# Second graph convolution and expert gating of 28 of 32 units moved into the slice-attention loop

### What is the reference?

```python
x = x + _L0_gnn_ref(_layernorm(x), adj, ...)          # normalised adjacency convolution
x = x + _L0_ffn_ref(_layernorm(x), ...)               # graph attention over 524288 edges picks 2 of 4 experts
#   inside: out = sum over experts e of g_e * (gelu(x @ W1[e] + b1[e]) @ W2[e] + b2[e])
x = x + _L1_gnn_ref(_layernorm(x), adj, W, bias, a)   # out = adj @ (x @ W) + bias; prelu
x = x + _L1_ffn_ref(_layernorm(x), ...)               # slice attention: softmax over 64 slices, state space scan, out_w
#   inside the scan: y = y + x_og * repeat(x_og @ fcD_w.T + Dp, P);  yg = y * silu(z)
```

### What was edited?

`second_stage` becomes `lead_stage` and handles the first four units only. The other 28 are done inside `slice_stage`: while unit n is in the slice loop, the convolution of unit n+4 is finished and the gating of unit n+5 is done, at fixed places between the instructions that were there. The result goes through HBM and is read back when its turn comes. The loop of the slice stage now holds eight units. The second bias of the experts is no longer turned and multiplied with the gates: a matmul of a row of ones with the row of all four biases starts each share's accumulation in the first stage. The turned adjacency that the first stage makes is stored to HBM and read back turned. The scan's skip term changes its form: it was spread over features by four matmuls and multiplied with the input, and is now put on the diagonal of the scan matrix by GpSimd and added on VectorE, so that `y` comes out of PSUM complete.

```diff
+                            sp.wait_ge(adjT_ready, u + 1)
+                            sp.dma_start(turned_rows[u], adjT[:, :, :]).then_inc(adjT_stored, 16)
...
+                        nc.tensor.matmul(share_ps[:, j % 2].rearrange("p e f -> p (e f)"), ones_row[:, :], b2_row[:, :],
+                                         start=True, stop=False, skip_group_check=True)
                         for k in range(HB):
                             last = nc.tensor.matmul(share_ps[:, j % 2, k // HID], hid[:, k, j * P:(j + 1) * P],
-                                                    w2_sb[:, k // HID, k % HID], start=(k % HID == 0),
-                                                    stop=(k % HID == HID - 1))
+                                                    w2_sb[:, k // HID, k % HID], start=False,
+                                                    stop=(k % HID == HID - 1), skip_group_check=True)
...
+                            wait_for(act, adjT_stored, 16 * new)
                             nc.scalar.copy(adjT[:, :, :], turn_ps[:, :, :]).then_inc(adjT_ready, 1)
...
-                def turn(q, u):
-                    before(pe, gateT_ready, q, u, 1)
-                    before(pe, gate_kept, q, u, 0)
-                    nc.tensor.transpose(gateT_ps[0:QE, 0:P], gate[:, u].rearrange("p j e -> p (j e)"),
-                                        ident[:, :]).then_inc(gateT_in_psum, 1)
-                    slot_ready(pe, adj_loaded, q, u)
-                    before(pe, adjT_ready, q, u, 2)
-                    for j in range(QUAD):
-                        last = nc.tensor.transpose(adjT_ps[:, u % 2, j], adj_sb[:, u, j], ident[:, :])
-                    last.then_inc(adjT_in_psum, 1)
-                    before(pe, gateT_ready, q, u, 0)
-                    before(pe, mixed_ready, q, u, 1)
-                    for j in range(QUAD):
-                        last = nc.tensor.matmul(bias_ps[:, j], gateT[:, u], b2_sb[:, j], start=True, stop=True)
-                    last.then_inc(bias_in_psum, 1)
+                pe.wait_ge(weights_loaded, 16 * 3)
 
                 def aggregate(q, u):
...
-                sweep(pe, units, [(0, turn), (1, aggregate), (2, project)])
+                sweep(pe, units, [(1, aggregate), (2, project)])
...
-            pairs = units // 2
+            turns = units // TURN
             start(0, 0)
-            with eng.Fori(0, pairs - 1) as q:
-                for u in range(2):
-                    unit(q, u, (q + u, 1 - u))
-            for u in range(2):
-                unit(pairs - 1, u, (pairs - 1, 1) if u == 0 else None)
+            with eng.Fori(0, turns - 1) as q:
+                for u in range(TURN):
+                    unit(q, u, (q + (u + 1) // TURN, (u + 1) % TURN), True, True)
+            for u in range(TURN):
+                n = (turns - 1) * TURN + u
+                unit(turns - 1, u, (turns - 1, u + 1) if u + 1 < TURN else None, n < more, n + 1 < more)
...
+                    done(pool, "skip_ready", q, u)
+                    for pr in range(PAIRS):
+                        nc.gpsimd.tensor_tensor(
+                            skip_part[:, pr], same[:, :].unsqueeze(1).to_broadcast([P, H, G]),
+                            skip[:, pr].unsqueeze(2).to_broadcast([P, H, G]),
+                            ALU.mult).then_inc(s["skip_part_ready"], 1)
+                    if convolved:
+                        done(pool, "g_done", q, u)
+                        pool.sem_inc(s["ready"], 1)
+                        pool.dma_start(x3_rows[q * TURN + (u + LEAD)], g_xo[:, :, :]).then_inc(g_stored, 16)
...
+                    done(pe, "xT_ready", q, u)
+                    for pr in range(PAIRS):
+                        for k in range(C):
+                            last = mm(bank[3][:, pr * H:(pr + 1) * H], xT[:, k, pr * P:(pr + 1) * P], skip_w[:, k],
+                                      start=(k == 0), stop=(k == C - 1))
+                    last.then_inc(s["skip_in_psum"], 1)
+                    if convolved:
+                        done(pe, "g_xs_ready", q, u)
+                        done(pe, "gram_taken", q, u)
+                        pe.wait_ge(g_adjT_loaded, q * (TURN * 16) + (u + 1) * 16)
+                        for j in range(QUAD):
+                            last = mm(turned_bank[:, j * P:(j + 1) * P], g_xs[:, j], g_adjT[:, j], start=True, stop=True)
+                        last.then_inc(s["g_yT_in_psum"], 1)
                     z_half(1)
 
-                    done(pe, "xT_ready", q, u)
+                    if convolved:
+                        done(pe, "g_yT_ready", q, u)
+                        done(pe, "skip_ready", q, u)
+                        for j in range(QUAD):
+                            last = mm(bank[3][:, j * P:(j + 1) * P], g_yT[:, j], g_w[:, :], start=True, stop=True)
+                        last.then_inc(s["g_sum_in_psum"], 1)
+                    if following:
+                        turn_x(*following)
...
-                    for k in range(C):
-                        last = mm(bank[3][0:H, 0:T], skip_w[:, k], xT[:, k, :], start=(k == 0), stop=(k == C - 1))
-                    last.then_inc(s["skip8_in_psum"], 1)
-                    if following:
-                        turn_x(*following)
-                    done(pe, "skip8_ready", q, u)
-                    done(pe, "zT_ready", q, u)
-                    for c in range(C):
-                        last = mm(block_of(4, c), spread[:, c], skip8[:, :], start=True, stop=True)
-                    last.then_inc(s["skip_in_psum"], 1)
-
-                    if following:
+                    if following:
+                        done(pe, "zT_ready", q, u)
                         done(pe, "xnT_ready", *following)
+                        logits(*following, 0)
+                        logits(*following, 1)
+                    if convolved:
+                        done(pe, "g_sum_taken", q, u)
...
+                        done(act, "g_scaled", q, u)
+                        for j in range(QUAD):
+                            last = nc.scalar.activation(g_xs[:, j], mixed[:, u % 2, j], ACT.Identity,
+                                                        scale=g_inv[:, j:j + 1], bias=g_offset[:, j:j + 1])
+                        last.then_inc(s["g_xs_ready"], 1)
...
+                        if k == 0 and convolved:
+                            done(act, "g_yT_in_psum", q, u)
+                            nc.scalar.copy(g_yT[:, :, :], turned_bank[:, :]).then_inc(s["g_yT_ready"], 1)
                     last.then_inc(s["zT_ready"], 1)
+                    if following:
+                        keep_xnT(*following)
...
+                def gate(i, parity, j):
+                    if j == 0:
+                        gate_steps.unit(i)
+                        dve.wait_ge(g_x_loaded, i * 16 + 16)
+                        dve.wait_ge(s["g_gate_kept"], i + 1)
+                    dve.wait_ge(share_loaded[j], i * 16 + 16)
+                    for e in range(EXPERTS):
+                        last = stt(out=mixed[:, parity, j], in0=share[:, j, e], scalar=g_gate[:, j, e:e + 1],
+                                   in1=mixed[:, parity, j] if e else g_x[:, j], op0=ALU.mult, op1=ALU.add)
+                        if e < EXPERTS - 1:
+                            gate_steps.link(last)
+                    last.then_inc(s["mixed_ready"], 1)
+
+                def measure_mixed(i, parity):
+                    dve.wait_ge(s["mixed_ready"], i * QUAD + QUAD)
+                    for j in range(QUAD):
+                        last = nc.vector.bn_stats(g_stats[:, j], mixed[:, parity, j])
+                    gate_steps.link(last)
+                    merge_statistics(nc, gate_steps, g_stats[:, :], g_mean[:, :], g_var[:, :], g_halves[:, :])
+                    ts(g_var[:, :], g_var[:, :], LN_EPS, None, ALU.add).then_inc(s["g_root_asked"], 1)
+                    gate_steps.end()
...
+                    done(dve, "skip_in_psum", q, u)
+                    tt(skip[:, :, :], bank[3][:, 0:PAIRS * H].rearrange("p (a h) -> p a h", a=PAIRS), skip_b[:, :, :],
+                       ALU.add).then_inc(s["skip_ready"], 1)
                     if following:
                         normalize(*following)
-                    done(dve, "skip8_in_psum", q, u)
-                    ts(skip8[:, :], bank[3][0:H, 0:T], skip_b[:, 0:1], None, ALU.add).then_inc(s["skip8_ready"], 1)
+                    for pr in range(PAIRS):
+                        done(dve, "skip_part_ready", q, u, pr + 1, PAIRS)
+                        last = tt(scan_f[:, pr], scan_f[:, pr], skip_part[:, pr], ALU.add)
+                    link(last)
+                    if convolved:
+                        done(dve, "g_sum_in_psum", q, u)
+                        tt(g_sum[:, :, :], bank[3][:, :].rearrange("p (j f) -> p j f", j=QUAD),
+                           g_bias[:, :].unsqueeze(1).to_broadcast([P, QUAD, P]), ALU.add).then_inc(s["g_sum_taken"], 1)
```

(173 more changed lines are left out.)

145 lines of the change are left out of this document (76 added, 69 removed).

### What does the profiler show before the change?

The page is one execution under the profiler, slowest core; times in us unless marked ns, Lnnn a source line. Parts: engine busy times, 40 slices in busy tenths (PEclk is TensorE's granted clock), DMA queues, the critical chain, the costliest instruction groups (busy, mean ns, idle before and its releaser), DMA issues. The chain is left out here.

```text
span 5367.6 us, 76686 instructions
## 1 busy us (share of the span) xinstructions
PE 3220.2 (60%) x24286; PEld 2576.5 (48%) x24286; DVE 4011.6 (75%) x10307; ACT 1632.0 (30%) x3061; POOL 1280.8 (24%) x1369
## 2 busy tenths in 40 slices
PE   4667777732222222222213433899999999999998
PEld 3555555521222222222213333677777777777777
DVE  8999999986777777777776774676676776666765
ACT  3444555521111111111111111343433434333433
POOL 0000000005777777777720000000010000010000
PEclk9888999865555555555555566999999999999999
DMA  2111111110111111111104442000000000000000
GB/s 82 57 51 55 57 57 57 53 62 9 11 11 11 11 11 11 11 11 11 11 4 152 135 125 61 16 13 13 19 13 13 13 13 13 18 14 13 13 13 9
DMA packets 260410, 179.40 MB, mean 33 GB/s; under 512 B 83668, under 2 KB 220032, under 8 KB 259864
## 3 DMA queue, kind: packets, MB, share of 16 engines
q1 hardware_dynamic: 216856, 139.85, 8.7%
q0 software_dynamic: 43264, 35.74, 3.9%
HBM read 110.97 MB, written 64.50 MB: 33 GB/s over the span
## 5 line engine op out<-in xcount | busy, mean ns | idle before, releaser
L1026 POOL DMA_INDIRECT att_rows<-table,att_edges x1152 | 1090.3, 946 | 398.0 <-issue 351.5
L1062 PE MATMUL att_sums_ps<-att_msg_parts,att_hot 128*128 128x60 bf16 x1152 | 81.0, 235 | 864.1 <-DVE att_msg_parts L1212 864.1
L1062 PEld LDWEIGHTS att_sums_ps<-att_msg_parts,att_hot 128*128 128x128 bf16 x1152 | 61.8, 125 | 875.8 <-DVE att_msg_parts L1212 875.8
L384 PE MATMUL one_share_ps<-one_w,one_hid 128*128 128x128 f32 x2048 | 321.8, 324 | 215.9 <-ACT one_share L491 188.2
L384 PEld LDWEIGHTS one_share_ps<-one_w,one_hid 128*128 128x128 f32 x2048 | 301.6, 235 | 252.9 <-ACT one_share L491 198.9
L1886 POOL DMA_DIRECT2D out<-hy_xo x32 | 25.5, 796 | 1547.2 <-DVE hy_xo L2406 1506.5
L1151 DVE TENSOR_TENSOR att_hot<-att_const_ps,att_near_f 128x2304 bf16<-128x2304 f32 x129 | 329.9, 2558 | 4.4
L1074 ACT COPY att_hotT<-att_hotT_ps 128x640 bf16<-128x640 bf16 (+1 forms) x258 | 152.3, 642 | 492.7 <-PE att_hotT_ps L1036 492.7
L362 POOL DMA_DIRECT2D sorted_edges<-sort_pairs x2 | 2.7, 1368 | 1161.1 <-DVE sort_pairs L726 1161.1
L431 PE MATMUL one_hid_ps<-one_xnT,one_w 128*128 128x512 f32 x512 | 256.2, 632 | 15.8 <-ACT one_hid L515 15.8
L2053 PE MATMUL hy_bank<-hy_yg,hy_mix_w 128*128 128x256 f32 x1024 | 239.9, 388 | 25.5 <-DVE hy_yg L2374 25.5
(11 more groups left out here) (454 smaller groups left out, 8821.3 us busy)
## 6 DMA issues: line engine op xcount, KB each, us to landing
shares<-one_share SPq DMA_DIRECT2D x32, 1024.0 KB, 4.2
g_share<-shares SPq DMA_DIRECT2D x32, 1024.0 KB, 5.7
att_rows<-table,att_edges POOLq DMA_INDIRECT x1152, 2.4
one_x<-in_x SPq DMA_DIRECT2D x32, 256.0 KB, 3.2
one_adj<-in_adj SPq DMA_DIRECT2D x32, 256.0 KB, 3.4
x<-one_xo SPq DMA_DIRECT2D x32, 256.0 KB, 2.4
g_x<-x SPq DMA_DIRECT2D x32, 256.0 KB, 6.0
g_adj<-in_adj SPq DMA_DIRECT2D x32, 256.0 KB, 6.3
```

The lines of the kernel that those rows point to most:

```text
L384: last = nc.tensor.matmul(share_ps[:, j % 2, k // HID], hid[:, k, j * P:(j + 1) * P], w2_sb[:, k // HID, k % HID], start=(k % HID == 0), s ...
L1026: nc.gpsimd.indirect_dma_start(out=rows[:, u, t, :], out_offset=None, in_=table, in_offset=bass.IndirectOffsetOnAxis(ap=edges[:, u, 0, t, ...
L1062: last = nc.tensor.matmul(sums_of(u % 2), hot[:, u % 2, t], msg_parts[:, u % 2, t], start=(t == 0), stop=(t == TILES - 1))
```

### What were the times without the change?

| | |
|---|---|
| median of 3 runs | 5373.06 us (5371.54 to 5377.02) |
| the profiled execution's own time | 5369.31 us |
| its span in the profile | 5367.6 us |
| busy: TensorE (PE) | 3220.2 us (60%) |
| busy: VectorE (DVE) | 4011.6 us (75%) |
| busy: ScalarE (ACT) | 1632.0 us (30%) |
| busy: GpSimd (POOL) | 1280.8 us (24%) |
| in the slice loop, 4000 to 4700 us | PE 648.52, DVE 475.32, ACT 279.79 of 700 us |
| in the first stage, 0 to 500 us | PE 308.30, DVE 465.63, ACT 209.53 of 500 us |

### What was predicted before the run?

The prediction took TensorE to bound the slice loop (busy 93% of a 62.8 us unit) and VectorE to set the first stage's pace. Its terms summed as 5373 - 420 + 10 + 10 + 35, about 5008 us, range 4930 to 5085.

### Did it help?

New time over old: 0.9301, so faster.

The changed kernel took 4999.42 us (median of 4 runs, 4997.32 to 5000.25) against 5375.02 us: a ratio of 0.9301, 95% interval 0.9285 to 0.9317. The profiled execution's span went from 5367.6 to 4998.5 us.

A forecast was written before the change was run, and what follows sets the result against it.

The forecast's parts named there:

- The second stage: Separate second convolution between gates and slice stage: with four units instead of 32 it keeps about 65 us, so about 420 go.
- The loop: Slice loop taking 28 moved units: TensorE bounds it, VectorE's extra work nearly fits idle time; about +10 us over 32 units.
- later exponentials: In the slice loop's unit: exponentials come later, which together with a late tail costs 0.9 us per unit.
- a late tail: End of the slice loop's unit, where most added VectorE work is put: with later exponentials, 0.9 us per unit.
- 1.85 us gap per two units: The slice loop's issue gap, 1.85 us per two units: three quarters of it were to come back.
- TensorE's own work would be nearly balanced: In the slice loop: two added groups of four matmuls, 1.06 us each; removed skip matmuls give about as much back.
- The start of the slice stage: Ahead of the slice loop: the first unit's gating adds about 10 us.
- The first stage: First stage: 128 added bias matmuls, about 1 us each, lengthen the TensorE chain VectorE waits for by perhaps 35 us.
- The way to a slower kernel: Slice loop: VectorE's in-order additions stall TensorE over 13 us in each of 28 units, about 5400 us; chance of slower 0.03.

### Why was the prediction right, and where its terms missed?

The time came within 9 us of the predicted 5008 us. Part of that closeness is luck: the term for the loop was some 20 us too high and the terms for the start of the slice stage and for the first stage 11 and 7 us too low, so that they partly cancelled.

**The main cause.** The kernel became 376 us faster (5375.0 to 4999.4 us) because the separate second-convolution stage shrank by 420.7 us while the slice loop that took over 28 of its 32 units did not grow (1920.1 to 1911.5 us over 31 units). TensorE bounds that loop: it was busy for 57.2 of 61.1 us in a unit, VectorE for 41.9. The moved work is mostly VectorE's, 9.3 us for each unit. When the woven matmuls alone were taken out, a unit with 51.8 us of VectorE work took 58.5 us, no longer than a unit without any woven work (42.5 us of it, 58.6 us). Over 31 units the loop was 139 to 152 us longer than TensorE's busy time in four kernels, whether VectorE worked for 1319 or for 1574 us. With everything of the change except the weaving the kernel took 5226.5 us: 227 us are the weaving's, and about 145 us come without it. In that kernel the separate stage still shrank by 117 us (VectorE's waits of 128 us in total for the bias matmuls behind the turned gates are gone), and the loop by 67 us; the longer first stage took 37 of it back. So the loop kept its length because two things met: the weaving put 58 us into it, and the other changes had taken 67 us out. How these 67 us divide between the new skip form, the longer loop body and the clock was not tried; saved returns of the hardware loop can be at most some 25 us of them, as the loop before was no more than that longer than 31 units without a return.

**The second stage, predicted 420 us less: right.** It measured 420.7. The estimate of what four units keep, first loads and drained pipeline included, came out: 77.9 us with the barrier.

**The loop, predicted 10 us more: mis-sized; it became 8.6 us shorter, 11 with the rest behind it.** The prediction charged 0.9 us per unit for later exponentials and a late tail and gave back three quarters of a 1.85 us gap per two units. As they stand these come to 3 to 8 us over 28 to 32 units, not 10. Measured, a woven unit is 0.35 us longer (61.12 to 61.47), about 10 us over 28. The last three of the 31 units hold no weaving and gave back 4 us, and fewer returns of the hardware loop (two instead of fourteen) with what else changed between units some 14. That TensorE's own work would be nearly balanced held: the eight new matmuls and the new skip form take 1.14 + 1.05 + 1.95 us, the two old skip groups took 1.90 + 1.99. TensorE's busy time in the unit fell from 57.2 to 56.7 us all the same; which groups gave that was not tried. The exponentials did come later: VectorE waits 2.2 us for them in every unit, and TensorE's idle time around the scan product and before the mixing matmuls rose from 0.29 + 0.72 to 0.88 + 1.00 us, which is 0.87. But the woven work is not what delays them: with no woven work at all these idle times were 0.92 and 1.04 us, and VectorE waited 1.9 us per unit. They came with the other changes to the loop, most likely the new skip form and its order; that was not tried apart. The tail of the unit fitted: VectorE filled its wait for the slice sums, 74.2 us over about eleven units before, with woven work until 24.3 us were left, and the 38.8 us in which it waited for the output sum are gone. Without the weaving these waits were 77.5 and 38.3 us.

**The start of the slice stage, predicted 10 us more: mis-sized, 21.** Gating the first moved unit took 7.6 us as expected. Another 9.0 us went by ahead of it, where VectorE waits longer for loads: 13.48 instead of 8.37 us for the weights, of which four more are loaded, and 8.96 instead of 3.19 us for the first unit's inputs. The other 4.5 us went into the first unit's front part, where TensorE's granted clock was 0.63 instead of 0.76. In three other kernels with the same start the whole stretch took 97.6 to 99.5 us instead of 103.1, so 15 to 17 us more than before is as good a figure.

**The first stage, predicted 35 us more: right; 42 here, 34 to 42 over four kernels with the same first stage.** 128 bias matmuls with a single row of contraction occupy TensorE for 165.5 us and sit in front of the chain that VectorE waits for; that wait rose from 38.4 to 77.2 us. Without these matmuls the gates were ready at 2811.4 us, 2811.6 before the change. That kernel still made the new stores of the turned adjacency, 256 KB for each of 32 units, so no cost of theirs is seen.

**The way to a slower kernel, TensorE stalled by over 13 us in each unit: did not come.** All woven work together cost the loop 58 us, 2.1 us for each of 28 units, most of it the matmuls' own time. When these alone were left out, the loop lost 49 of the 58 us.

### What carries over to other kernels?

A stage that one engine bounds can be moved into a loop that another engine bounds at nearly the price of its work on the second engine alone: add up what it brings to the engine that sets the loop, here 2.2 us of matmuls in 61, and put the rest where rows show the other engine waiting. Look also for what is left behind at the old place: a small bias matmul moved out of one stage cost 34 to 42 us in another, where the chain that VectorE waits for passes through TensorE. A longer body of a hardware loop can be worth having: eight units in it instead of two were worth 30 us here. And test such a move with the moved work left out of the loop: here that showed that 145 of the 376 us were not the move's.

### What did the runs show of the hardware that was not expected?

A return of the hardware loop cost about 5.0 us of the loop's time in the woven kernel (two units in the loop instead of eight: 44.8 us more over nine more returns), against an expected 1.6. In the kernel before, the loop was only 25 us longer than 31 units without a return, over fourteen returns, so that one cost about 1.8 us; why it is dearer in the woven kernel was not tried.
The clock also moved units that do the same work: without weaving, units took 58.59 us at a granted clock of 1.00 and 60.26 us at 0.94, with 53.5 and 56.9 us of TensorE time. The Trainium skill, "TensorE: Matmul & The Clock Gate", Part 1, states that the clock has two levels, 1.2 GHz for an idle array and 2.4 GHz for a busy one; the slow groups behind the loop's idle time agree with that, at 3.76 us against 1.97 for the same eight records. Only twelve of 31 units took 58.6 us without weaving, and the other nineteen were together 37 us longer than that. This is more than the 23 us that are missing where taking the weaving out gave back 58 us and not the 81 us expected from the shortest units.
